# Causal attention in two layers: score products on half of the array's rows, and the causal mask added by VectorE

## The edit

Keys are held once, without the zeros and the copies. A score product takes only its own head's half of the rows: 48 rows for MX, 51 for ST. The mask products are gone; in a diagonal block VectorE adds the mask (float32, zeros in front of the triangle, cut to the block's width) and takes the maximum in one instruction for each head, where it took one reduction for up to four heads. The smallest diagonal blocks hold two heads, not four. VectorE's loop over quads is written out, and GpSimd has fewer memsets.

```diff
-    return full + [(i, j, n, c, (i + 1) * P) for i, n in ((0, 4), (1, 2), (2, 1), (3, 1)) for j in range(0, 4, n)]
+    return full + [(i, j, n, c, (i + 1) * P) for i, n in ((0, 2), (1, 2), (2, 1), (3, 1)) for j in range(4 // n)]
...
-        mask_ts = sb("mask_ts", [P, P], BF16)
+        later = sb("later", [P, CH])
...
-        Kn = sb("Kn", [P, 2, 2, 3 * CH], BF16)
+        Kn = sb("Kn", [P, 2, 3 * CH], BF16)
...
-        Kr = sb("Kr", [P, 2, 2, T], BF16)
+        Kr = sb("Kr", [P, 2, T], BF16)
...
@@ TensorE, max_block
+                p0 = ROWS * (j0 % 2)
...
                 for h in range(heads):
-                    j = j0 + h
+                    a = j0 // 2 + h
                     dst = MX[:, b % RING, h * width:(h + 1) * width]
-                    mm = pe.matmul(dst, Q[:, j // 2, at + i * P:at + (i + 1) * P],
-                                   K[:, j // 2, j % 2, k * CH:k * CH + width], start=True, stop=k < c)
-                    if k == c:
-                        mm = pe.matmul(dst[:, i * P:(i + 1) * P], ident16[:, :], mask_ts[:, :], start=False, stop=True)
+                    mm = pe.matmul(dst, Q[p0:p0 + MROW, a, at + i * P:at + (i + 1) * P],
+                                   K[p0:p0 + MROW, a, k * CH:k * CH + width], start=True, stop=True)
                 mm.then_inc(s_max, 1)
@@ TensorE, scores
+                p0 = ROWS * (j % 2)
                 for tile, t0, col in tiles:
-                    mm = pe.matmul(bank[:, col:col + CH - t0], K[:, j // 2, j % 2, tile * P:(tile + 1) * P],
-                                   Q[:, j // 2, at + t0:at + CH], start=True, stop=True)
+                    mm = pe.matmul(bank[:, col:col + CH - t0], K[p0:p0 + MROW + 3, j // 2, tile * P:(tile + 1) * P],
+                                   Q[p0:p0 + MROW + 3, j // 2, at + t0:at + CH], start=True, stop=True)
@@ VectorE, max_chunk
-                    dve.reduce_max(maxp[:, c % 2, 4 * i + j:4 * i + j + heads, k],
-                                   MX[:, b % RING, 0:heads * width].rearrange("p (h n) -> p h n", h=heads), AX_X)\
-                       .then_inc(s_red, 1)
+                    if k < c:
+                        dve.reduce_max(maxp[:, c % 2, 4 * i + j:4 * i + j + 1, k], MX[:, b % RING, :], AX_X).then_inc(s_red, 1)
+                        continue
+                    for h in range(heads):
+                        at = 4 * i + j + 2 * h
+                        part = MX[:, b % RING, h * width:(h + 1) * width]
+                        ins = dve.tensor_tensor_reduce(part, part, later[:, CH - width:], 1.0, -3e38, ALU.add, ALU.max,
+                                                       maxp[:, c % 2, at:at + 1, k])
+                    ins.then_inc(s_red, 1)
...
-                with dve.Fori(0, QUADS - 1) as g:
+                for g in range(QUADS - 1):
```

More of the change, by code:

```diff
@@ L47 @@
 MASKS = ["mask_ts"]
+MASKS_W = [P]
 REST = ["Wo", "W1", "W2", "Wq1", "Wk1", "Wv1", "Wo1", "A", "B", "H1", "H2", "W3"]
@@ L58, in offsets @@
     first = at
-    for n in MASKS:
-        off[n] = (at, P)
-        at += P
+    for n, w in zip(MASKS, MASKS_W):
+        off[n] = (at, w)
+        at += w
     for n, w in list(zip(REST, REST_W)) + [(n, KH) for n in COLS]:
@@ L64, in offsets @@
         at += w
-    return off, first, first + P * len(MASKS), at
+    return off, first, first + sum(MASKS_W), at
 OFF, FIRST_END, MASKS_END, PACK_W = offsets()
@@ L331, in load_keys @@
                 for h in range(2):
-                    load(K[ROWS * h:ROWS * h + MROW, :, h, k * CH:(k + 1) * CH], k_quad, g, h, k, landed)
+                    load(K[ROWS * h:ROWS * h + MROW, :, k * CH:(k + 1) * CH], k_quad, g, h, k, landed)
             def load_near(g, k):
@@ L380, in _ @@
                     if L == 0 and k == 0:
-                        sp.wait_ge(s_c16, 2)
-                        sp.wait_ge(s_cst, 7)
+                        sp.wait_ge(s_cst, 5)
                     stored(L, k)
@@ L387, in _ @@
                 if L == 0:
-                    sp.wait_ge(s_cst, 11)
+                    sp.wait_ge(s_cst, 7)
                 for k in range(NC - 1):
@@ L408, in _, with last_rows @@
         def _(pool):
-            pool.memset(Qn[:, :, :], 0.0).then_inc(s_cst, 1)
-            pool.memset(Qr[:, :, :], 0.0).then_inc(s_cst, 1)
             pool.memset(mhalf[:, :], -0.5).then_inc(s_cst, 1)
             pool.memset(Vq[:, :, :, :], 0.0).then_inc(s_cst, 1)
-            pool.wait_ge(s_cst, 4)
+            pool.wait_ge(s_cst, 2)
             pool.memset(Vq[:, :, :, HD:HD + 1], 1.0).then_inc(s_cst, 1)
             for h in range(2):
+                pool.wait_ge(s_cst, 3 + h)
+                pool.memset(Kn[ROWS * h + ROWS // 2:ROWS * (h + 1), :, :], 1.0).then_inc(s_cst, 1)
+            def last_rows(h):
                 pool.wait_ge(s_cst, 5 + h)
[L419 to L426, removed]
+                pool.memset(Kr[ROWS * h + ROWS // 2:ROWS * (h + 1), :, :], 1.0).then_inc(s_cst, 1)
             def add_bias(phase, name, c):
@@ L518, in first_values @@
                     take_values(L, 0, k)
+            pool.wait_ge(s_cst, 5)
             for c in range(NC):
                 split_keys(0, c)
-                pool.wait_ge(s_k3, c + 1)
-                rest_of_keys(*divmod(c, 2))
-                pool.wait_ge(s_cst, 8 + c)
+                if c < 2:
+                    pool.wait_ge(s_k3, c + 1)
+                    last_rows(c)
+                    pool.wait_ge(s_cst, 6 + c)
             first_values(0)
@@ L827, in _ @@
                 project(0, c)
-            pe.wait_ge(s_c16, 4)
+            pe.wait_ge(s_c16, 2)
             for L in range(2):
@@ L950, in _ @@
                 act.dma_start(angles[:, f, CH:T], table[:, CH:T]).then_inc(s_ang[1], 16)
-            act.dma_start(W[:, FIRST_END:MASKS_END], pack[:, FIRST_END:MASKS_END]).then_inc(s_masks, 16)
+            act.dma_start(later[:, CH - P:], pack[:, FIRST_END:MASKS_END]).then_inc(s_masks, 16)
             for c in range(NC):
@@ L1124, in mlp1 @@
                             normalise(3 * NC + c)
-            for h in range(2):
-                dve.memset(Kn[ROWS * (1 - h):ROWS * (2 - h), :, h, :], 0.0).then_inc(s_c16, 1)
+            dve.memset(later[:, 0:CH - P], 0.0).then_inc(s_c16, 1)
             dve.wait_ge(s_w1, 32)
@@ L1134, in _ @@
                     dve.wait_ge(s_masks, 16)
-                    dve.tensor_copy(mask_ts[:, :], w("mask_ts")).then_inc(s_c16, 1)
+                    dve.wait_ge(s_c16, 1)
             third_part(0, NC - 1)
```

## The program it belongs to

```python
x = layernorm(x + attention0(x))        # 16 heads, 4 key groups, rotary
x = layernorm(x + W2(gelu(W1 x)))
x = layernorm(x + attention1(x))        # 16 heads
x = layernorm(x + gated_mlp(x))

# attention, for each head:
scores = where(causal, q @ k.T / sqrt(8), -inf)
out = softmax(scores) @ v
```

## Baseline

| | before |
|---|---|
| time, median of 3 | 1177.39 us |
| span of the profiled execution | 1176.5 us |
| TensorE matmul busy | 1105.9 us (94%) |
| VectorE busy | 830.1 us (71%) |
| ScalarE busy | 697.2 us (59%) |
| share of the chain of waits: PE, DVE, ACT | 77%, 15%, 2% |
| of it, MX products (L596, bf16) and ST products (L624) | 17%, 18% |
| of it, mask products (L599) | 2% |
| of it, sums (L642) | 21% |
| of it, reductions (L1028) | 12% |
| VectorE busy from 60 to 120 us | 58.44 us |

### One profiled run, no edit

One profiled execution on the slowest core, in us unless ns is written; L12 is line 12 of the kernel. 1 busy time (PEld: TensorE's weight loads), 2 busy tenths in 40 slices (PEclk: granted clock), 3 DMA queues, 4 the chain that ended last, 5 costly groups with the idle time before them and its releaser, 6 DMA issues.

```text
span 1176.5 us, 22670 instructions
## 1 busy us (share of the span) xinstructions
PE 1105.9 (94%) x6752; PEld 450.2 (38%) x6752; DVE 830.1 (71%) x1624; ACT 697.2 (59%) x1368; POOL 176.8 (15%) x327
## 2 busy tenths in 40 slices
PE   6689999899999999997799999999999999899996
PEld 3232333333333334464233333333333334445544
DVE  7999888788878884337998888888888854400402
ACT  2155667677767778744356777677677778421320
POOL 7400002011100221312100020002011300100000
PEclk9699999999999999999999999999999999999998
DMA  5640000001010100005300010100001000000000
GB/s 190 222 174 15 29 22 15 19 27 35 2 33 13 34 2 2 2 1 188 102 1 28 16 35 7 36 21 15 15 28 34 1 2 1 1 0 1 19 0 18
DMA packets 37719, 41.33 MB, mean 35 GB/s; under 512 B 4208, under 2 KB 35952, under 8 KB 37488
## 3 DMA queue, kind: packets, MB, share of 16 engines
q1 hardware_dynamic: 36080, 32.79, 9.1%
q10 hardware_dynamic: 1536, 7.29, 1.7%
HBM read 26.03 MB, written 13.63 MB: 34 GB/s over the span
## 4 chain that ended last, share of the span: by engine, by line
PE 77%; DVE 15%; issue 3%; ACT 2%; DMA 1%; SPq 1%; POOL 0%; ACTq 0%; POOLq 0%; DVEq 0%
PE OT L642 21%; PE ST L624 18%; PE MX L596 17%; DVE maxp L1028 12%; PE ST L822 9%; PE MX L759 2%; PE MX L599 2%; ACT work L887 2%; PE ST L773 1%; PE MX L706 1%; PE ST L811 1%; PE MT L607 1%; DVE X L1072 1%; PE OT L751 1%; PE MT L727 1%
## 5 line engine op out<-in xcount | busy, mean ns | idle before, releaser
L1028 DVE TENSOR_REDUCE maxp<-MX 128x1 f32<-128x512 f32 (+3 forms) x1120 | 683.0, 668 | 102.8 <-PE MX L596 51.7
L887 ACT ACTIVATE work<-ST 128x512 f32<-128x512 f32 (+1 forms) x1152 | 580.9, 575 | 267.2 <-PE ST L624 263.1
L642 PE MATMUL OT<-work,Vq 128*32 128x512 f32 (+3 forms) x2560 | 294.7, 542 | 1.6 <-POOL work L464 1.6
L596 PE MATMUL MX<-Kn,Qn 128*128 128x512 bf16 (+3 forms) x768 | 252.0, 352 | 24.4 <-DVE maxp L1028 14.7
L624 PE MATMUL ST<-Qn,Kn 128*128 128x512 bf16 (+3 forms) x768 | 218.9, 341 | 9.8 <-issue 5.3
L596 PE MATMUL MX<-Kr,Qr 128*128 128x512 bf16 (+3 forms) x512 | 178.3, 363 | 4.0 <-DVE maxp L1028 3.7
L624 PE MATMUL ST<-Qr,Kr 128*128 128x512 bf16 (+3 forms) x512 | 156.4, 360 | 2.0 <-ACT work L887 0.5
L596 PEld LDWEIGHTS MX<-Kn,Qn 128*128 128x128 bf16 x768 | 74.7, 98 | 179.4 <-DVE maxp L1028 149.4
L822 PE MATMUL ST<-work,W 128*128 128x512 f32 x256 | 110.2, 592 | 0.0
L624 PEld LDWEIGHTS ST<-Qn,Kn 128*128 128x128 bf16 x768 | 70.7, 98 | 86.4 <-ACT work L887 40.5
L461 POOL TENSOR_TENSOR waited<-mhalf 128x4 f32<-128x4 f32 x96 | 19.0, 198 | 555.7 <-ACT work L887 555.7
(11 more groups left out here) (114 smaller groups left out, 623.3 us busy)
## 6 DMA issues: line engine op xcount, KB each, us to landing
Kr<-k_all SPq DMA_DIRECT2D x64, 96.0 KB, 2.3
Qn<-q_all SPq DMA_DIRECT2D x48, 96.0 KB, 2.3
Kn<-k_all SPq DMA_DIRECT2D x48, 96.0 KB, 2.3
W<-pack ACTq DMA_DIRECT2D x1, 3658.0 KB, 15.5
q_all<-O SPq DMA_DIRECT2D x8, 384.0 KB, 2.7
k_all<-O SPq DMA_DIRECT2D x8, 384.0 KB, 3.3
q_all<-O SPq DMA_DIRECT2D x8, 256.0 KB, 3.0
k_all<-O SPq DMA_DIRECT2D x8, 256.0 KB, 3.3
```

Of the source, the lines that this page charges most:

```text
L596: mm = pe.matmul(dst, Q[:, j // 2, at + i * P:at + (i + 1) * P], K[:, j // 2, j % 2, k * CH:k * CH + width], start=True, stop=k < c)
L642: mm = pe.matmul(OT[32 * j:32 * j + 32, t0:CH], Vq[:, tile, j, :], probs[:, u % SLOTS, j, col:col + CH - t0], start=(tile == 0), stop=(u i ...
L887: act.activation(probs[:, u % SLOTS, j, 0:WIDTH[u]], ST[:, (4 * u + j) % RING, 0:WIDTH[u]], ACT.Exp).then_inc(s_exp, 1)
L1028: dve.reduce_max(maxp[:, c % 2, 4 * i + j:4 * i + j + heads, k], MX[:, b % RING, 0:heads * width].rearrange("p (h n) -> p h n", h=heads), ...
```

## Measured

New time over old: 1.0118, so slower.

The changed kernel takes 1191.74 us (median of four runs, 1183.77 to 1198.81) against 1177.2 us before (median of four): a ratio of 1.0118, 95% interval 1.007 to 1.0167. It is slower by about 14 us. The profiled executions, which the rows come from, have spans of 1186.3 us and 1176.5 us.

The account below looks back on a forecast made before the run. VectorE was to become the limit in attention: at 93% busy a layer's 420 us become 378 to 397 us, saving 46 to 84 us in all, taken as 55 us for new waits; 1122 us, range 1085 to 1162.

Parts of the forecast that it names:

- the gain expected (55 us): Whole kernel: the saving taken from 46 to 84 us over both layers, since new waits between three engines were likely.
- the sum: Attention of both layers: 420 us a layer become 378 to 397 us, saving 23 to 42 us each.
- Products on alternating halves of the rows may run side by side: Attention, TensorE: about half of the bf16 products overlap, as quarter-column sums did (eight records in 1.06 us).
- TensorE falls well under VectorE's load: Attention: without 512 mask products (about 24 us) and with halves side by side, TensorE's load drops below VectorE's.
- give a few us back: Starts of the layers, bound by VectorE: they lose a few us of the saving.
- VectorE as the limit: Attention, 60 to 480 us: VectorE's 344 us busy become 351 to 369 us, and it sets the pace.
- at 93% busy: Attention: VectorE, with some idle time from one in-order TensorE stream, brings a layer's 420 us to 378 to 397 us.
- the 46 to 84 us that I summed: Attention of both layers: total saving, from 23 to 42 us a layer, before allowing for new waits.
- VectorE's price: Diagonal blocks: a chunk's maxima go from about 6.2 us to 6.6 or 7.7 us, 7 to 25 us a layer.
- About 1160 us: Whole kernel if halves don't run side by side: only the masks' 24 us less VectorE's addition stays.
- The slower side that I named: Masked maximum at half the reduction's rate: some 7 us on each of 32 chunks, near 1240 us; slower had chance 0.11.

## Review

### Why the prediction was wrong

The prediction was 1122 us, from 1177 us, with a range of 1085 to 1162 us; the kernel took 1191.74 us. Below, a start is the first part of a layer's attention, where VectorE set the pace, and the rest is the attention behind it.

The main cause of the slowdown: with score products on half of the rows, TensorE's granted clock stays at its lower level through the starts of both layers' attention, 0.53 of full speed from 30 to 120 us and 0.54 from 555 to 635 us, where it had been 0.89 and 0.98. The starts lose 27.7 us by that and by VectorE's mask together, and the rest of the attention wins back only 18.1 us. With products on 128 rows in the starts alone (and the keys held with their zeros), and half rows behind them, the clock there was 0.83 and 0.92 and the kernel took 1172.18 us, faster than before. With half rows and no mask anywhere the starts still lost 18.5 us at a clock of 0.54 and 0.60; with 128 rows throughout and VectorE's mask they lost 5.5 us.

The mask has its share. Half rows without any mask took 1169.57 us, and 128 rows with VectorE's mask 1175.51 us, both a little under the 1177 us of before: the kernel is slower only with half rows and the mask together.

Of the 65 us between the gain expected (55 us) and the loss of the profiled run (9.8 us), 27.7 us stand in the starts, for which the sum held nothing, and 37 us in the rests, which gained 18.1 of the 55 us.

That the clock, and not some other cost of half rows, takes the time in the starts is the reading that fits all runs: eight records of sums, untouched by the change, take 1.94 us there for 1.06 us; the changed kernel's first start falls 13.1 us behind up to its second finished chunk, and takes 34.15 us for 34.72 us from there to the third, on half rows too but with the clock back at 0.98 to 1.00; and between runs of one program the time goes with the clock (the changed kernel: 1183.77 us at a mean of 0.921, 1198.81 us at 0.907; the one with 128 rows in the starts: 1164.97 us at 0.966, 1178.21 us at 0.948). But the one run with half rows and a high clock in a whole start had it from extra 128-row products (0.95 in the second layer), and these cost more than the clock gave back: 1239.38 us. So the clock and the half rows aren't fully separated.

(The Trainium skill, "TensorE: Matmul & The Clock Gate", Part 1, says that TensorE's clock is granted by how busy it has been. The records' busy time alone would not have told this: TensorE is recorded busy for 77.42 of 90 us at 0.53, and for 76.15 of 90 us at 0.89.)

Point by point:

- **"Products on alternating halves of the rows may run side by side": right.** In the long stretches two MX products together take 0.39 us, as long as one, and TensorE's busy time falls from 351 to 322 of 360 us.
- **"TensorE falls well under VectorE's load", the failed step.** It took a TensorE with less to do as a TensorE with time to spare. In the starts the clock falls with half-row products (0.53), and at 1.2 GHz TensorE holds VectorE up: VectorE's busy time from 60 to 120 us went from 58.44 to 49.33 of 60 us. The starts, of which the prediction said that they "give a few us back", lose 27.7 us.
- **VectorE as the limit, "at 93% busy": too high, and the part of the failed step that lies in the rests.** VectorE reached 310.52 of 360 us (86%) and 293.35 us (81%). The saved products became a wait of TensorE for ScalarE's exponentials (0.82 us in one step near 428 us), ahead of sums and maximum blocks in the same order; a step there stayed at 2.90 us. So the 46 to 84 us that I summed were 18.1 us in the rests.
- **VectorE's price: right.** 7 to 25 us a layer were expected. Read off the timeline, masked maxima follow each other every 0.25, 0.38, 0.51 and 0.65 us for 128 to 512 columns: 4 x 1.79 = 7.2 us a chunk, against the 6.2 us that the prediction worked out for before, or some 16 us a layer. VectorE's busy time agrees: 859.1 us for 830.1 us, 14.5 us a layer.
- **"About 1160 us" if the halves don't run side by side: too low.** That was the masks' 24 us less VectorE's addition. With 128-row products and the mask moved to VectorE the kernel took 1175.51 us: TensorE's gain and VectorE's price nearly cancel.
- **The slower side that I named**, a masked maximum at half the rate of the reduction, did not happen: 724 ns against 683 ns at 512 columns.

### What to carry to other kernels

Where another engine sets TensorE's pace, look at the granted clock stage by stage before taking work from TensorE: a lighter TensorE can drop to its lower level and become the limit, as it did here (0.53 for 0.89 in the first start). Here it paid a little to keep the 128-row form, zeros and all, in the stages that feed VectorE, and to use the half rows where TensorE is dense (1172.18 us, against 1177.2 us before and 1191.74 us with half rows throughout). And a product saved in an order that waits for two consumers in turn is worth only what the next wait in that order leaves.

### What the runs showed of the hardware

- A 128-row product behind a 48-row one costs idle time ahead of its load: 122 us for 512 mask products at mixed clocks, 0.44 us at each change in a start at the lower clock (in the kernel with extra 128-row products). With the mask on TensorE and half-row scores the kernel took 1329.72 us.
- Sixteen dense 128-row products lifted the clock, but with half-row products behind them it was 0.50 again from 50 to 60 us (the burst ended at 40.30 us).
- The maximum with an added mask is two instructions on VectorE, 724 ns and 141 ns at 512 columns; they overlap, so that one masked maximum follows the other every 0.65 us.
- The kernel with half-row products throughout and VectorE's mask varies more from run to run: 1183.77 to 1198.81 us in four runs, with a mean clock of 0.907 to 0.921, where the one with 128 rows throughout and the same mask stayed within 1174.13 to 1176.71 us in ten.
